# A graph network on one core: units in another order, and h and the last rows turned by DMA

## The chip, the cores and the metric

The kernel runs on one core of a Trainium2 chip. The metric is device time in microseconds of one launch, the median of several executions; lower is better. The profile is of one execution.

## What is computed

Cut to what matters. x has 128 batches of 64 nodes with 256 features, adj the 0/1 links of each batch.

```python
h = relu(layernorm(x))                                  # no affine part
for l in range(3):                                      # three layers, on h
    si, sj = h @ attn_w[l, :256], h @ attn_w[l, 256:]
    scores = leaky(si[:, :, None] + sj[:, None, :] + attn_b[l], 0.2)
    attn = softmax(where(adj + eye > 0, scores, -inf))
    z = layernorm(h + attn @ h) * g1[l] + beta1[l]
    ff = gelu(z @ W1[l] + b1[l]) @ W2[l] + b2[l]        # 256 -> 1024 -> 256
    h = layernorm(z + ff) * g2[l] + beta2[l]
x = x + h
r = relu(layernorm(x))
out = x + r + sum(r @ w.T for w in weights) + take(bias, adj, axis=0).sum(axis=2)
```

## The kernel before, in words

The 8192 rows are 16 groups of 512 rows (four tiles of 128 rows, two batches a tile). One layer of one group is a **unit**, so there are 48 units, and each has a **slot** in which TensorE multiplies its feed-forward part. A slot has eight steps c = 0 to 7, one for each 128 of the 1024 hidden features. In step c `first_product` (L885, six 128x512 matmuls of `ht` with W1) fills a PSUM bank, ScalarE takes the gelu (`act`, L564) and its f16 copy (`act_hi`, L568), VectorE the rest that the copy lost (`act_lo`, L832), and `second_product` (L898) multiplies both with W2 three steps later. Products are of f16 halves, high and low, three to a product, to keep f32 accuracy.

Around the unit `now` of a slot the same program text works on its neighbours: `v` (one slot back) has its tail: `y` and its statistics in step 3, normalized on ScalarE in step 5 (L602), and scaled and shifted on GpSimd into the next layer's input `xs` (L513, L517). `w` (one ahead) has its attention turned (L931) and mixed (L954) in steps 0 and 1, the result `u` and its statistics on VectorE in step 2 (L733, L683), the reciprocal deviation on GpSimd (L451, L453), and is normalized in place to `h` on ScalarE around step 3 (L551, L588). `s` (two ahead) has its dot products `dots_junk` on VectorE in steps 0 and 1 (L710) and its scores in step 3. `e` (three ahead), if it begins a group, has its input normalized and its mask made. A group whose last layer is done goes on as `v`, `a2` and `a3` (one, two and three slots back): x is loaded again (`x_again`, which GpSimd adds to, L478), last statistics and one-hot labels (`onehot`, shown as stage<-adjt_h, L777, 8 of them), counts on TensorE (L1000), then the last rows' product (L977, L979) and `result` (L806).

**Turning.** TensorE needs `h` with features on partitions. In step 5 `turn(h, h_turned)` makes eight f32 transposes (L908) into the two banks `ps_s` and `ps_t`; in step 6 ScalarE copies each bank to f16 (`ht`, L557) and VectorE subtracts that from the bank to have the low half (`ht`, L789). `first_product` of the next slot waits for both. The last rows `last_n` are turned the same way in step 1 of `a3`, with L584 on ScalarE and L723 on VectorE.

**Order.** `Unit` derives layer and group from the slot: four groups make a team, and a turn of 12 slots has layer 0 of four groups, then layer 1, then layer 2. So a group's layers stand four slots apart, and the ends of four groups in four slots in a row, once in 12 slots. The first and the last turn are written out; the two between are a hardware loop. Each engine runs its own program in order, and semaphores tie them together; SyncE issues all DMAs, in order too. In that program `wait_ge` of one DMA holds all those behind it.

Of the kernel before, what the change touches and what calls it, by code (L numbers as in the profile page):

```python
# [36 lines left out]
P = 128  # L37
N = 64
# [12 lines left out]
TEAM = 4  # L51
TURN = L * TEAM
# [7 lines left out]

class Unit:

    def __init__(self, B, j, units):
        self.B, self.j, self.units = B, j, units
        self.fixed = isinstance(B, int)
        self.p = j // TEAM % L

    def there(self):  # L70
# [24 lines left out]


def gnn_block(nc, x, adj, adjt_g, attn_w, attn_b, w1, b1, w2, b2, g1, g1_row, beta1, beta1_row, g2, beta2, wl, lab, out):
# [7 lines left out]
    with ctx:  # L105
# [65 lines left out]
        ht = [sb(f"ht{i}", [P, 2, K, ROWS], F16) for i in range(2)]  # L171
# [17 lines left out]
        rt = sb("rt", [P, 2, K, ROWS], F16)  # L189
# [14 lines left out]
        ps_k = (ps_s, ps_t)  # L204
# [101 lines left out]
        U = G * L  # L306

# [4 lines left out]
        MEASURED_IN = {-3: 1, -2: 2, -1: 3, 5: 12, 7: 13, 10: 14, 11: 15}  # L312
# [4 lines left out]
        def program(eng, body):  # L317
# [26 lines left out]
        def _(sp):  # L344
            def load_columns():
                for tile, row in ((g1_c, g1), (beta1_c, beta1), (b1_c, b1)):
                    sp.dma_start(tile[:, :, :], row).then_inc(columns_in, 16)
# [27 lines left out]
            def body(B, j):  # L375
                e, v, a3 = (Unit(B, j + i, U) for i in (3, -1, -3))
                coming = Unit(B, MEASURED_IN.get(j, -1), U)
                if j == -BEFORE:
                    sp.dma_start(x_in[e.j % 2][:, :, :], x_g[0]).then_inc(x_loaded[e.j % 2], 16)
                if j in MEASURED_IN and coming.there():  # L380
# [3 lines left out]
                    sp.dma_start(x_in[coming.j % 2][:, :, :], x_g[n]).then_inc(x_loaded[coming.j % 2], 16)  # L384
# [14 lines left out]
                if e.fixed and B == 0 and j in W2_SLOTS:  # L399
                    load_w2(W2_SLOTS[j])  # L400
                if e.fixed and B == 0 and j == LAST_MAP_SLOT:
                    load_last_map()
                if v.ends():

                    n = v.group()
                    wait(sp, x_ready, Unit(B, j - 2, U).done(2, 2))
                    sp.dma_start(x_again[:, :, :], x_g[n]).then_inc(x_again_loaded, 16)
                    wait(sp, adjt_h_ready, n)
                    for s in range(2):
                        sp.dma_start(adjt_in[s * N:(s + 1) * N, :], adjt_g[n]).then_inc(adjt_loaded, 16)  # L410
                if a3.ends():
# [5 lines left out]
            program(sp, body)  # L417
# [4 lines left out]
        def _(pool):  # L422
# [32 lines left out]
            def body(B, j):  # L455
# [600 lines left out]
```

## Time and profile before

| | |
|---|---|
| three runs, median (lowest to highest) | 1506.07 us (1505.91 to 1512.93) |
| the profiled execution, its own time | 1507.29 us |
| its span, first to last instruction | 1505.5 us |
| TensorE busy; VectorE busy | 1338.5 us (89%); 1292.6 us (86%) |
| ScalarE busy; GpSimd busy | 1018.9 us (68%); 780.5 us (52%) |
| mean granted TensorE clock | 0.984 of full speed |
| DMA | 8.8% of 16 engines' span |

Busy is the time in which an engine worked on at least one instruction of the kind; shares are of the span. The records of an instruction can overlap the next one's by a few hundredths of a microsecond. PE is TensorE, DVE VectorE, ACT ScalarE, POOL GpSimd, SP SyncE.

### The profile page before, as it was taken

The page shows a single profiled execution, that of the slowest core. Times are in us where ns is not written, and L with a number is a line of the kernel's source. Part 1 is how long each engine was busy: PE and PEld are TensorE (multiplying, and loading weights), DVE is VectorE, ACT ScalarE, POOL GpSimd, SP SyncE. Part 2 cuts the span into 40 slices and gives each one's busy share as a digit, 9 for nine tenths or more (in the row PEclk, how much of TensorE's full clock was granted, in tenths as well). Part 3 has the DMA queues.
Part 4 walks back from the last instruction along what each step waited for, and adds up shares of the span by engine and source line. Part 5 has one row for each costly group of instructions (what it writes and reads, how often), then busy time and mean ns, then how long its engine had stood idle before and what let it go on. Part 6 is the DMA issues. An engine that isn't in the chain of part 4 may idle for free.

```text
span 1505.5 us, 26811 instructions
## 1 busy us (share of the span) xinstructions
PE 1338.5 (89%) x8768; PEld 919.1 (61%) x8768; DVE 1292.6 (86%) x3560; ACT 1018.9 (68%) x1677; POOL 780.5 (52%) x627
## 2 busy tenths in 40 slices
PE   5898888887988999898988999899898899999996
PEld 4566666554655766665655666566565576666653
DVE  6788788789998888788999788787999987878865
ACT  3577767776765776767866567768776677676752
POOL 2444645665543554655655345547655456465643
PEclk9999999999999999999999999999999999999998
DMA  7100100011100100001110010001110000000011
GB/s 252 47 1 1 42 1 1 19 53 40 39 22 15 46 2 1 1 22 32 46 42 22 15 39 1 1 1 39 42 40 33 15 15 1 1 1 22 22 37 62
DMA packets 42331, 42.82 MB, mean 28 GB/s; under 512 B 10800, under 2 KB 38480, under 8 KB 42192
## 3 DMA queue, kind: packets, MB, share of 16 engines
q1 hardware_dynamic: 42192, 41.09, 8.8%
q8 instruction: 73, 1.20, 0.3%
q14 instruction: 66, 0.54, 0.1%
HBM read 32.69 MB, written 8.39 MB: 27 GB/s over the span
## 4 chain that ended last, share of the span: by engine, by line
DVE 41%; ACT 23%; issue 21%; PE 8%; POOL 5%; DMA 1%; DVEq 0%; ACTq 0%; SPq 0%; POOLq 0%
DVE act_lo L832 11%; DVE stats L683 6%; DVE dots_junk L710 5%; ACT y L602 4%; ACT act L564 4%; DVE u L733 3%; DVE stage L777 3%; ACT L564 3%; DVE ht L789 3%; ACT L597 3%; POOL rstd L451 3%; PE ps_h L885 2%; ACT u L588 2%; PE ps_f L898 2%; ACT expd L597 2%
## 5 line engine op out<-in xcount | busy, mean ns | idle before, releaser
L885 PE MATMUL ps_h<-ht,w_hi 128*128 128x512 f16 x1536 | 460.6, 382 | 50.0 <-DVE ht L789 44.0
L898 PE MATMUL ps_f<-w_hi,act_hi 128*128 128x256 f16 x1536 | 422.4, 275 | 42.1 <-DVE y L745 42.0
L564 ACT ACTIVATE act<-ps_h,b_f 128x512 f32<-128x512 f32 x384 | 260.6, 679 | 244.0 <-PE ps_h L885 243.0
L898 PE MATMUL ps_f<-w_lo,act_hi 128*128 128x256 f16 x1536 | 421.8, 275 | 0.0
L898 PE MATMUL ps_f<-w_hi,act_lo 128*128 128x256 f16 x1536 | 421.7, 275 | 0.0
L832 DVE SCALAR_TENSOR_TENSOR act_lo<-act,act_hi 128x512 f16<-128x512 f32 x384 | 330.3, 873 | 12.8 <-ACT act_hi L568 8.2
L885 PE MATMUL ps_h<-ht,w_lo 128*128 128x512 f16 x768 | 292.8, 381 | 0.0
L451 POOL TENSOR_TENSOR rstd<-var,half 128x4 f32<-128x4 f32 x128 | 153.8, 1202 | 259.6 <-DVE neg_mean L693 259.6
L568 ACT ACTIVATE act_hi<-act 128x512 f16<-128x512 f32 x384 | 242.0, 630 | 27.4
L885 PEld LDWEIGHTS ps_h<-ht,w_hi 128*128 128x128 f16 x1536 | 148.7, 98 | 159.4 <-ACT act L564 28.2
L490 POOL TENSOR_TENSOR hb<-u,g_r 128x1024 f32<-128x1024 f32 x48 | 130.7, 2722 | 165.7 <-ACT u L588 165.7
L898 PEld LDWEIGHTS ps_f<-w_hi,act_hi 128*128 128x128 f16 x1536 | 151.1, 98 | 99.7 <-issue 33.2
L898 PEld LDWEIGHTS ps_f<-w_lo,act_hi 128*128 128x128 f16 x1536 | 151.4, 99 | 40.7 <-issue 0.6
L898 PEld LDWEIGHTS ps_f<-w_hi,act_lo 128*128 128x128 f16 x1536 | 151.4, 99 | 18.6
L472 POOL TENSOR_TENSOR diag<-delta,s_ij 128x256 f32<-128x256 f32 x48 | 40.3, 839 | 195.1 <-DVE s_ij L710 192.4
L789 DVE SCALAR_TENSOR_TENSOR ht<-ps_s,ht 128x512 f16<-128x512 f32 x48 | 32.8, 682 | 126.1 <-ACT ht L557 126.1
L551 ACT ACTIVATE u<-u,shift,rstd 128x256 f32<-128x256 f32 x96 | 52.4, 593 | 126.4 <-POOL shift L453 126.4
L885 PEld LDWEIGHTS ps_h<-ht,w_lo 128*128 128x128 f16 x768 | 75.6, 98 | 91.9 <-issue 2.2
L496 POOL TENSOR_TENSOR hb<-hb,c_r 128x1024 f32<-128x1024 f32 x48 | 118.0, 2458 | 0.2
L710 DVE CUSTOM_DVE_ANT_0 dots_junk<-xs,attn_r,attn_b_r 128x256 f32<-128x256 f32 x192 | 105.5, 549 | 2.3 <-issue 2.3
L602 ACT ACTIVATE y<-y,shift,rstd 128x256 f32<-128x256 f32 x192 | 99.0, 586 | 10.0 <-POOL shift L453 10.0
L692 DVE TENSOR_SCALAR var<-mv 128x4 f32<-128x4 f32 x128 | 100.9, 788 | 4.4
(107 smaller groups left out, 2247.1 us busy)
## 6 DMA issues: line engine op xcount, KB each, us to landing
x_in<-in_x SPq DMA_DIRECT2D x16, 512.0 KB, 4.3
stage<-in_x SPq DMA_DIRECT2D x16, 512.0 KB, 4.0
out<-stage SPq DMA_DIRECT2D x32, 256.0 KB, 2.2
stage<-in_w SPq DMA_DIRECT2D x6, 1024.0 KB, 8.7
adjt_in<-in_adj_t SPq DMA_DIRECT2D x32, 128.0 KB, 2.7
adj_in<-in_adj SPq DMA_DIRECT2D x16, 128.0 KB, 3.9
attn_r<-in_attn_w SPq DMA_DIRECT2D x1, 768.0 KB, 5.1
stage<-in_wl SPq DMA_DIRECT2D x1, 512.0 KB, 4.0
```

The lines of the kernel that those rows point to most:

```text
L451: nc.gpsimd.tensor_tensor(rstd[:, ln, :], var[:, ln, :], half[:, :], ALU.pow).then_inc(done, 1)
L490: nc.gpsimd.tensor_tensor(hb[w.j % 2][:, :, :], h[:, :, :], rows_of(g1_r, w.p), ALU.mult).then_inc(hg_ready, 1)
L496: nc.gpsimd.tensor_tensor(hb[w.j % 2][:, :, :], hb[w.j % 2][:, :, :], rows_of(c1_r, w.p), ALU.add).then_inc(hb_ready, 1)
L564: nc.scalar.activation(act32[:, c % RING, :], ps_h[c % 2][:, :], ACT.Gelu, bias=b1_f[:, now.p, c:c + 1], scale=1.0 / (SA * SW)).then_inc(a ...
L568: nc.scalar.activation(act_hi[:, c % RING, :], act32[:, c % RING, :], ACT.Copy, scale=SA).then_inc(act_hi_ready, 1)
L602: nc.scalar.activation(xn[:, r, :], y[:, r, :], ACT.Identity, bias=shift[:, LN_Y, r:r + 1], scale=rstd[:, LN_Y, r:r + 1]).then_inc(xn_read ...
L683: nc.vector.bn_stats(stats[:, ln, r, :], of[:, r, :]).then_inc(done, 1)
L692: nc.vector.tensor_scalar(var[:, ln, :], mv[:, ln, :, 1], eps, scale, ALU.add, ALU.mult).then_inc(var_done, 1)
L710: nc.vector.tensor_tensor_reduce(dots_junk[:, i, :], xs[s.j % 3][:, r, :], attn_r[:, s.p, i, :], 1.0 / SA, attn_b_r[:, s.p:s.p + 1] if i = ...
L832: nc.vector.scalar_tensor_tensor(out=act_lo[:, chunk % RING, :], in0=act32[:, chunk % RING, :], scalar=SA, in1=act_hi[:, chunk % RING, :], ...
L885: mm = nc.tensor.matmul(ps_h[c % 2][:, :], a[:, v.p, k, c * P:(c + 1) * P], ht[v.j % 2][:, b, k, :], start=(k == 0 and n == 0), stop=(k == ...
L898: mm = nc.tensor.matmul(ps_f[r // 2][:, r % 2, :], a[:, c % RING, r * P:(r + 1) * P], b[:, v.p, c, :], start=(c == 0 and r % 2 == 0 and n ...
```

## The change

Three things change together.

1. **Order.** A string gives the layer of each of the 48 slots; the n-th slot with a layer's digit is group n. After 12 slots it runs 2 1 0 2 1 0, so that from slot 15 to slot 36 a group ends every third slot; its layers stand four to six slots apart. The last four groups still end in the last four slots. All 48 slots are written out, and there is no loop. Input buffers come from a table (`x_buffers`), and `off` has five.
2. **The split.** `h` is split before it is turned: in step 4 ScalarE makes `h_hi`, 128x1024 in f16, in one instruction (L619), behind step 4's gelu and before the exponentials; in step 5 VectorE makes `h_lo` (L797) out of `h` and `h_hi`, both in SBUF. `last_n` likewise in `r_hi` (ScalarE, step 2 of `a2`) and `r_lo` (VectorE, step 4 of `a2`, L803).
3. **The turn.** SyncE issues a transposing DMA for each half (L366), 256 KB from SBUF to SBUF, 96 for `h` and 32 for the last rows. TensorE's transposes of `h` and `last_n`, the copies out of `ps_s` and `ps_t` and the waits on these banks are gone.

```diff
-TEAM = 4
-TURN = L * TEAM
+TURN = 12
+OFFS = 5
+ORDER = "000011012120120210210210" "210210210210201021112222"
...
-            for j in range(-BEFORE, TURN):
-                body(0, j)
-            with eng.Fori(1, G // TEAM - 1) as B:
-                for j in range(TURN):
-                    body(B, j)
-            for j in range(TURN + AFTER):
-                body(G // TEAM - 1, j)
+            for j in range(-BEFORE, U + AFTER):
+                body(j)
...
+            def turn(to, of, done):
+                sp.dma_start_transpose(to.rearrange("p r k i -> p (r k) i"), of[:, :, :].rearrange("p r d -> p (r d)")).then_inc(done, 16)
...
+                if w.there():
+                    sp.wait_ge(h_hi_ready, w.done(1, 1))
+                    wait(sp, hidden, upto(v, C))
+                    turn(ht[w.j % 2][:, 0, :, :, :], h_hi, ht_in)
+                    sp.wait_ge(h_lo_ready, w.done(1, 1))
+                    turn(ht[w.j % 2][:, 1, :, :, :], h_lo, ht_in)
+                if a2.ends():
+                    sp.wait_ge(r_lo_ready, g + 1)
+                    turn(rt[:, 0, :, :, :], r_hi, rt_in)
+                    turn(rt[:, 1, :, :, :], r_lo, rt_in)
...
-                    if c == 6 and w.there():
-                        for k in range(K):
-                            act.wait_ge(h_turned, w.done(K, k + 1))
-                            nc.scalar.activation(ht[w.j % 2][:, 0, k, :], ps_k[k][:, :], ACT.Copy, scale=SA).then_inc(ht_hi_ready, 1)
+                    if c == 4 and w.there():
+                        wait(act, ht_in, w.done(32))
+                        act.wait_ge(h_ready, w.done(R, R))
+                        nc.scalar.activation(h_hi[:, :, :], h[:, :, :], ACT.Copy, scale=SA).then_inc(h_hi_ready, 1)
...
+                    if c == 5 and w.there():
+                        wait(dve, ht_in, w.done(32))
+                        dve.wait_ge(h_hi_ready, w.done(1, 1))
+                        nc.vector.scalar_tensor_tensor(out=h_lo[:, :, :], in0=h[:, :, :], scalar=SA, in1=h_hi[:, :, :],
+                                                       op0=ALU.mult, op1=ALU.subtract).then_inc(h_lo_ready, 1)
...
-                            pe.wait_ge(ht_hi_ready, now.done(K, K))
-                            pe.wait_ge(ht_lo_ready, now.done(K, K))
+                            pe.wait_ge(ht_in, now.done(32, 32))
...
-                    if c == 5 and w.there():
-                        pe.wait_ge(h_ready, w.done(R, R))
-                        turn(h, h_turned)
```

**The second half of a slot on ScalarE.** Before, in a slot without a group's end:

```order
L564 ACTIVATE act<-ps_h,b_f 128x512
L568 ACTIVATE act_hi<-act 128x512
L597 ACT_TABLE_LOAD
L597 ACTIVATE expd<-shifted,ln_sp 64x4x64 x2
L564 ACT_TABLE_LOAD
L564 ACTIVATE act<-ps_h,b_f 128x512
L568 ACTIVATE act_hi<-act 128x512
L602 ACTIVATE y<-y,shift,rstd 128x256 x4
L557 ACTIVATE ht<-ps_s 128x512
L557 ACTIVATE ht<-ps_t 128x512
L564 ACTIVATE act<-ps_h,b_f 128x512
```

And now, from the same gelu of step 4 to that of step 6:

```order
L595 ACTIVATE act<-ps_h,b_f 128x512
L599 ACTIVATE act_hi<-act 128x512
L619 ACTIVATE h_hi<-u 128x1024
L627 ACT_TABLE_LOAD
L627 ACTIVATE expd<-shifted,ln_sp 64x4x64 x2
L595 ACT_TABLE_LOAD
L595 ACTIVATE act<-ps_h,b_f 128x512
L599 ACTIVATE act_hi<-act 128x512
L632 ACTIVATE y<-y,shift,rstd 128x256 x4
L595 ACTIVATE act<-ps_h,b_f 128x512
```

Two copies behind the normalization of `y` are gone, and one of twice the width (`h_hi`, named u by its buffer) stands ahead of the exponentials.

**The end of a slot on VectorE, where a group two slots back has ended (`a2`).** Before, in a turn's first slot with a group in `a2` and in `a3`:

```order
L773 CAST adjt_h<-adjt_in 128x512
L777 TENSOR_SCALAR stage<-adjt_h,labels 128x512 x4
L796 TENSOR_TENSOR adj_f<-adj_in,delta 128x256
L799 TENSOR_SCALAR off<-adj_f 128x256
L806 SCALAR_TENSOR_TENSOR stage_0<-ps_a,x_1 128x512
L832 SCALAR_TENSOR_TENSOR act_lo<-act,act_hi 128x512
L777 TENSOR_SCALAR stage<-adjt_h,labels 128x512 x4
L782 TENSOR_REDUCE row_sum<-expd 128x4
L784 RECIPROCAL inv_sum<-row_sum 128x4
L789 SCALAR_TENSOR_TENSOR ht<-ps_s,ht 128x512
L789 SCALAR_TENSOR_TENSOR ht<-ps_t,ht 128x512
L806 SCALAR_TENSOR_TENSOR stage_0<-ps_a,x_1 128x512
```

And now, in a slot of the three that repeat:

```order
L803 TENSOR_TENSOR r_lo<-stage_0,r_hi 128x1024
L862 SCALAR_TENSOR_TENSOR act_lo<-act,act_hi 128x512
L797 SCALAR_TENSOR_TENSOR h_lo<-u,h_hi 128x1024
L810 CAST adjt_h<-adjt_in 128x512
L814 TENSOR_SCALAR stage<-adjt_h,labels 128x512 x4
L826 TENSOR_TENSOR adj_f<-adj_in,delta 128x256
L829 TENSOR_SCALAR off<-adj_f 128x256
L862 SCALAR_TENSOR_TENSOR act_lo<-act,act_hi 128x512
L814 TENSOR_SCALAR stage<-adjt_h,labels 128x512 x4
L819 TENSOR_REDUCE row_sum<-expd 128x4
L821 RECIPROCAL inv_sum<-row_sum 128x4
L862 SCALAR_TENSOR_TENSOR act_lo<-act,act_hi 128x512 x2
```

The two `ht` are gone and nothing of `a3` stands here any more; `h_lo` and `r_lo` have come in ahead of the one-hot labels.

**SyncE over two slots of the three.** Nothing but loads and stores stood here before. Now:

```order
L407 DMA x_in<-in_x 128x4x256
L430 DMA stage_1<-in_x 128x4x256
L433 DMA adjt_in<-in_adj_t 64x512 x2
L366 DMA_TRANSPOSE ht<-h_hi 128x8x128
L366 DMA_TRANSPOSE ht<-h_lo 128x8x128
L412 DMA adj_in<-in_adj 128x4x64
L366 DMA_TRANSPOSE ht<-h_hi 128x8x128
L366 DMA_TRANSPOSE ht<-h_lo 128x8x128
L366 DMA_TRANSPOSE rt<-r_hi 128x8x128
L366 DMA_TRANSPOSE rt<-r_lo 128x8x128
```

The turns stand behind the slot's loads in the one queue, and those of the last rows behind those of `h`.

## Rows read from the trace of the kernel before

**Rows 1.** The page: its span, and busy time, share and instructions of each engine.

```profile
span 1505.5 us, 26811 instructions
...
PE 1338.5 (89%) x8768; PEld 919.1 (61%) x8768; DVE 1292.6 (86%) x3560; ACT 1018.9 (68%) x1677; POOL 780.5 (52%) x627
```

**Rows 2.** Busy time by stretch: start:end, us; engines' busy us (x instructions), clock, DMA share, GB/s.

```profile
506.12:867.90 361.78, 328.18 (x2170) 223.96 (x2169) 318.82 (x873) 251.40 (x417) 191.32 (x152) 0.98 0.08 23
893.57:920.41 26.84, 24.66 (x168) 17.19 (x167) 22.57 (x62) 19.11 (x32) 14.13 (x12) 1.00 0.01 2
1001.88:1029.64 27.76, 24.86 (x168) 17.09 (x167) 23.42 (x72) 19.10 (x32) 14.13 (x12) 1.00 0.00 1
1276.29:1302.84 26.55, 24.62 (x169) 17.23 (x168) 22.48 (x62) 19.15 (x31) 14.78 (x12) 1.00 0.00 1
1195.53:1224.61 29.08, 29.08 (x204) 20.58 (x203) 23.20 (x61) 20.82 (x35) 13.98 (x11) 1.00 0.06 19
1056.49:1090.09 33.60, 29.11 (x176) 18.95 (x175) 33.12 (x87) 23.31 (x41) 21.06 (x17) 0.90 0.15 44
```

**Rows 3.** The waits over the span: who waited for what, us in total, times, longest.

```profile
ACT u L551 <- POOL shift L453: 126.4, 47, 7.5
DVE ht L789 <- ACT ht L557: 126.1, 34, 4.0
```

**Rows 4.** Timeline, ScalarE, an ordinary slot: start us, us, engine, line, out<-in.

```profile
1287.87 1.09 ACT L551 ACTIVATE u<-u,shift,rstd 128x256 f32<-128x256 f32 x2 [2.91 <-POOL shift L453]
...
1291.79 0.63 ACT L568 ACTIVATE act_hi<-act 128x512 f16<-128x512 f32 x1
...
1297.34 2.06 ACT L602 ACTIVATE y<-y,shift,rstd 128x256 f32<-128x256 f32 x4
1299.30 0.57 ACT L557 ACTIVATE ht<-ps_s 128x512 f16<-128x512 f32 x1
...
1300.26 0.67 ACT L564 ACTIVATE act<-ps_h,b_f 128x512 f32<-128x512 f32 x1
```

**Rows 5.** Timeline, VectorE, the same slot.

```profile
1274.56 2.36 DVE L832 SCALAR_TENSOR_TENSOR act_lo<-act,act_hi 128x512 f16<-128x512 f32 x2
1276.85 1.49 DVE L710 CUSTOM_DVE_ANT_0 dots_junk<-xs,attn_r,attn_b_r 128x256 f32<-128x256 f32 x1
...
1278.27 0.41 DVE L710 CUSTOM_DVE_ANT_0 dots_junk<-xs,attn_r 128x256 f32<-128x256 f32 x1
...
1299.91 0.69 DVE L789 SCALAR_TENSOR_TENSOR ht<-ps_s,ht 128x512 f16<-128x512 f32 x1 [3.77 <-ACT ht L557]
```

**Rows 6.** Timeline, GpSimd, the same slot.

```profile
1276.45 1.60 POOL L517 TENSOR_TENSOR xs<-xs,beta_r 128x512 f32<-128x512 f32 x1
```

**Rows 7.** Durations by line, VectorE: ns min/median/max, first and last start, forms.

```profile
L832 DVE SCALAR_TENSOR_TENSOR act_lo<-act,act_hi x384: 673/684/2872, 57.7 to 1464.2; 128x512 f16<-128x512 f32 x192
L789 DVE SCALAR_TENSOR_TENSOR ht<-ps_s,ht x48: 657/692/692, 50.9 to 1433.4; 128x512 f16<-128x512 f32 x48
L659 DVE SCALAR_TENSOR_TENSOR w_lo<-stage,w_hi x6: 1216/1754/2292, 31.0 to 273.8; 128x1024 f16<-128x1024 f32 x6
```

**Rows 8.** Timeline, TensorE, the turn of h in the same slot.

```profile
1292.40 0.60 PE L908 MATMUL ps_s<-ident,u 128*128 128x128 f32 x4
1292.84 0.60 PE L908 MATMUL ps_t<-ident,u 128*128 128x128 f32 x4
```

**Rows 9.** The page's DMA issues: KB each, median us from issue to landing.

```profile
out<-stage SPq DMA_DIRECT2D x32, 256.0 KB, 2.2
...
adjt_in<-in_adj_t SPq DMA_DIRECT2D x32, 128.0 KB, 2.7
adj_in<-in_adj SPq DMA_DIRECT2D x16, 128.0 KB, 3.9
```

**Rows 10.** Timeline, VectorE, a heavy slot.

```profile
1062.99 2.27 DVE L832 SCALAR_TENSOR_TENSOR act_lo<-act,act_hi 128x512 f16<-128x512 f32 x1
...
1088.26 1.39 DVE L683 BATCH_NORM_STATS2 stats<-x_in 128x6 f32<-128x256 f32 x4
```

More of the change, by code:

```diff
@@ L170, in gnn_block @@
         h = u
-        ht = [sb(f"ht{i}", [P, 2, K, ROWS], F16) for i in range(2)]
+        h_hi = sb("h_hi", [P, R, D], F16)
+        h_lo = sb("h_lo", [P, R, D], F16)
+        ht = [sb(f"ht{i}", [P, 2, R, K, P], F16) for i in range(2)]
         hb = [sb(f"hb{i}", [P, R, D]) for i in range(2)]
@@ L716, in body @@
                         dve.wait_ge(x_ready, a2.done(2, 2))
-                        statistics(LN_LAST, x2[a2.j % 2], last_stats)
-                    if c == 1 and a3.ends():
-                        g = a3.group()
-                        for k in range(K):
-                            dve.wait_ge(rt_hi_ready, g * K + k + 1)
-                            nc.vector.tensor_tensor(rt[:, 1, k, :], ps_k[k][:, :], rt[:, 0, k, :], ALU.subtract).then_inc(rt_lo_ready, 1)
+                        statistics(LN_LAST, x2[a2.group() % 2], last_stats)
                     mix_step = c == 2 and w.there()
@@ L766, in body @@
                         statistics(LN_Y, y, y_stats)
+                    if c == 5 and w.there():
[3 more added lines that the diff above has]
+                                                       op0=ALU.mult, op1=ALU.subtract).then_inc(h_lo_ready, 1)
+                    if c == (4 if now.there() else 7) and a2.ends():
+                        g = a2.group()
+                        wait(dve, rt_in, g * 32)
+                        dve.wait_ge(r_hi_ready, g + 1)
+                        nc.vector.tensor_tensor(r_lo[:, :, :], last_n, r_hi[:, :, :], ALU.subtract).then_inc(r_lo_ready, 1)
                     if c in (5, 6) and a2.ends():
@@ L932, in body @@
                         mm.then_inc(p_turned, 1)
-                    if c == 1 and a3.ends():
-                        g = a3.group()
-                        pe.wait_ge(last_norm, g * R + R)
-                        wait(pe, ht_lo_ready, upto(now, K))
-                        wait(pe, pt_ready, upto(w, 1))
-                        turn(last_n, r_turned)
                     if c == 1 and w.there():
@@ L959, in body @@
                         pe.wait_ge(diag_ready, s.done(1, 1))
-                        wait(pe, ht_lo_ready, upto(now, K))
-                        if a3.ends():
-                            pe.wait_ge(rt_lo_ready, a3.group() * K + K)
+                        wait(pe, scored, s.done(R))
                         nc.tensor.matmul(ps_s[:, 0:R * N], blocks[:, :], diag[:, :, :].rearrange("p r n -> p (r n)"),
```

201 lines of the change are left out of this document (100 added, 101 removed).

## The prediction

> **What bounds the kernel now.** I read the page first, then the busy times by slot, the waits, and last the timelines of one slot on three engines. The page shows TensorE busy 89% of the span and VectorE 86% [rows 1]: two engines near full, and neither is full in the mean, so the limit has to be looked for by slot. I put the slot's edge at its first gelu on ScalarE. An ordinary slot, in which no group ends, is 26.55 us where the program is written out and 26.84 in the loop, with 24.6 us of TensorE, 22.5 of VectorE and 19.2 of ScalarE [rows 2]. No engine is full. A turn of 12 slots takes 361.8 us, 39.7 more than twelve ordinary loop slots (322.1), so each group's begin and end cost 9.9 us. There are two kinds of such slots: in the one of 29.08 us TensorE is busy all the time (last rows' turn and product), in the one of 33.60 VectorE for 33.1 (one-hot labels, statistics) [rows 2].
>
> The ordinary slot is set by a ring of engines. ScalarE gets the reciprocal deviation of `u` at 1287.87, after 2.91 us of idle time, and then works without a gap to the end of step 6's `act_hi` near 1301.6 (gelu and copy from 1300.26) [rows 4]: 13.7 us. One slot earlier that moment is 1275.05. From it VectorE runs two `act_lo`, the dot products, `u` and its statistics, and GpSimd the deviation, to 1287.87: 12.8 us [rows 5]. The two make 26.55. The idle time that the change aims at is VectorE's 3.77 us ahead of the low half of `ht` [rows 5], 126.1 us over the span; ScalarE's wait for GpSimd is as large, 126.4 [rows 3]. The first lies beside ScalarE's gapless run, so its end gives back only what then moves on the ring.
>
> **The change, part by part.** The sum is made against the profiled execution's own 1507.3 us (span 1505.5 and 1.8 around it); the median of the runs is 1.2 lower. The bound for "no difference" is 0.5%, 7.5 us.
>
> *ScalarE's part of the ring.* Two copies of `ht` go: they hold the engine from 1299.30 to 1300.26, 0.96 us. One `h_hi` of the same elements comes, with one start in place of two and SBUF in place of PSUM as source; bounds 0.96 and 1.2 (twice the 0.57), I take 1.06. So the run gets 0.1 longer. It comes ahead of `y`'s normalization (1297.34), which with GpSimd's four operations behind it is 1.0 later [rows 4].
>
> *VectorE's part.* Of the two `act_lo` (2.36 us together, at 1274.56) the first now is done before ScalarE's step 6, as nothing holds VectorE there: up to 1.2 off the ring. Against it: both are slow because GpSimd works on `xs` until 1278.05 [rows 6]. Alone, `act_lo` takes 0.68 [rows 7]; the dot product beside GpSimd 1.49 and the next, when GpSimd is done, 0.41 [rows 5]. With GpSimd 1.0 later, one more dot product falls under it, 1.1. Net 0.1 off, between 1.1 off and 1.2 on. An ordinary slot should be 26.65 (25.5 to 27.8): 22 written-out slots lose 0.1, 24 former loop slots win 0.19. **-2.4 us.**
>
> *TensorE.* Eight transposes leave a slot, two groups of four 0.44 apart [rows 8]: 0.87 us. TensorE has 1.9 us to spare in the ordinary slot, so there it is worth nothing, and would be worth 0.87 only where TensorE is full.
>
> *The low halves.* Two VectorE operations out of PSUM go, 0.69 at the longest in 48 cases, 1.3 in all. `h_lo` of 128x1024 reads two operands from SBUF, as the weights' `w_lo` of the same size does: 1.22 to 2.29 us [rows 7]. It hides in the 3.77 + 1.3 us now free; in a slot where VectorE is full it does not.
> The rows show that two-SBUF operations can be held long: `act_lo` 0.67 at the least, 2.87 at the most, `ht` from PSUM never [rows 7]. [...]
>
> *Slots with a begin or an end.* Every third slot is now of each kind.
> a2: the slot of 33.60 carried also the input's statistics (1.39 and 0.6 of aggregates) and one `act_lo` held by GpSimd's x_again addition (2.27, 1.6 over 0.68) [rows 10]; these move to another slot. With 1.3 of `ht` off, 1.2 for `h_lo`, 1.2 for `r_lo` and one operation more that is held (1.6, as there): 33.6 - 2.0 - 1.6 - 1.3 + 1.2 + 1.2 + 1.6 = 32.7, or 6.05 over 26.65. Bounds: 31.1, nothing held, and 34.9, both new ones at 2.3.
> a3: 29.08 less two turns of 0.87 is 27.3, 0.7 over.
> v: the slot with the next input's statistics cost 27.76 against 26.84, 0.9 [rows 2], and half of the 1.6 for x_again: 1.7.
> Together 8.45 a group against 9.9, 1.45 less, for the twelve groups that end before the last four: **-17.4 us.**
>
> *The transposing DMAs.* No row shows one. From below: a plain store of 256 KB lands 2.2 us after its issue. A transposed row of 128 f16 values is 256 bytes, 1024 such rows a DMA; `adj_in` has 512 pieces of 256 bytes and takes 3.9 us, `adjt_in` the same 128 KB in 64 long ones 2.7 [rows 9]. Small pieces cost 1.2 us for 512, 2.4 for 1024, so 4.6 with the 2.2; from above twice `adj_in`, 7.8. I take 4.6, as it is built from the nearest pieces. How much is free? `h_hi` starts at 1292.4 [rows 4], is done at 1293.5, `h_lo` between 1294.7 and 1296.5. TensorE needs it when the old low half came, 1301.2 [rows 5], and VectorE's `u` would notice it about 1 us later. So 5.7 us are free at the worst and a DMA of 4.6 is hidden. The high half has 1.2 us or more of lead. What covers it is ScalarE's run from step 4 to 6; were the slot 2 us shorter, it would show.
> Ahead of the first slot and behind the last nothing hides a turn. Before, 0.87 on TensorE, 1.1 on ScalarE, 1.3 on VectorE; now 1.1, 1.2 and 4.6: 3.6 us more at each end. **+7.2 us.**
> SyncE: the turn waits behind the slot's loads, which wait for things done in the slot before; the stores behind it wait for step 6 anyway. Nothing.
>
> Sum: 1507.3 - 2.4 - 17.4 + 7.2 = 1494.7 us, by the median 1493.5. I predict **1493 us**, 0.9% faster.
>
> **The rivals.**
> *A. The ring gets shorter.* If the second dot product isn't caught under GpSimd, an ordinary slot is 25.6: another 1.0 in 46 slots, 46 us, 1447 us. For it: VectorE has 4 us idle that it loses entirely. Against: the 1.49 and 2.36 of operations under GpSimd [rows 5].
> *B. The turn comes late (slower).* TensorE, in order, waits for `ht_in` at step 0 and everything behind it in its queue waits too: second products of the old unit, the attention's turn and mix. It decides from a DMA of about 6 us up, where SyncE's issue and landing no longer end by 1302.2. At the upper end, 7.8, the low half of 1296.5 lands at 1304.3, 2.1 us late: 48 x 2.1 = 101 us, 1594 us. If the low half's DMA in addition were served only after the high half's, both of 7.8 from 1293.5 on, landing would be at 1309.1, 6.9 late, 331 us, 1824. For it: two queued DMAs a slot where now there are nearly none. Against: all DMAs of 256 KB and less land within 3.9 us.
> A page has a price for this. The Trainium skill (VectorE: DVE Perf Modes, The three transpose paths) gives 1309 ns for one 128x128 block of 2 bytes through the DMA and 390 ns through TensorE; eight blocks would be an estimated 10.5 us, 4.8 us late in each of 48 slots, about 1723 us. No trace here bears it out or refutes it.
> *C. The lock gets worse (slower).* If `act_lo` of step 6 and two dot products are held by GpSimd, and `h_lo` in turn holds GpSimd's `hb` and so moves `xs` back by half a microsecond more, an ordinary slot is 27.3: 0.65 x 46 = 30 us, 1523 us. For it: two new operations with two SBUF operands. Against: VectorE's spare time in the second half.
> *D. The order brings nothing:* the a2 slot at 34.9 gives 2.2 x 12 = 26 us back, 1519 us; it goes with C.
>
> **How the numbers follow.** My forecast 0.45 (its own range 1475 to 1512), A 0.25, B 0.17, C and D 0.13. Of the forecast's 0.45, 0.28 lie under 1498.5, 0.14 within 7.5 us of 1506 and 0.03 above. A is all faster (0.24; 0.01 the same). B 0.02 the same and 0.15 slower; C and D 0.02 and 0.11. Faster 0.52, the same 0.19, slower 0.29. The range is from 1435, somewhat beyond A, to 1565, which takes in C and D and the weak part of B; what is left out is the strong part of B (0.12) and a ring shorter than A (0.06).
>
> **What would show it.** Right: ordinary steps with VectorE no longer waiting for `ht`, and ScalarE's gapless run unchanged with `h_hi` of 1.06 us in it; PE's first product not waiting for a DMA; DMA_TRANSPOSE landing in 4 to 5.5 us; a period of three slots near 88.4 us, of which the one with the labels is 32.7. A: three slots near 85.4. B: PE waiting for a DMA at every slot's first product, tens of microseconds in total, and TensorE's mean clock lower. C: means above 1.5 us for `h_lo` and above 0.8 for the dot products. The forecast is wrong if the turns land later than 6 us, or if the a2 slot stays above 34.

## The result, and the profile after

Slower: 1557.45 us median of four runs (1554.13 to 1559.00) against 1507.56 for the kernel before on the same chip, a ratio of 1.0334 with a 95% interval of 1.0313 to 1.0355. That is 50 us more, where 13 fewer had been forecast. The profiled execution took 1558.15 us, its span 1556.4, at a mean granted TensorE clock of 0.946 (0.984 before).

First the page of the kernel after, its busy times, which answer to [rows 1].

```profile
span 1556.4 us, 24540 instructions
...
PE 1310.0 (84%) x8256; PEld 869.3 (56%) x8256; DVE 1352.3 (87%) x3496; ACT 1020.3 (66%) x1613; POOL 805.8 (52%) x627
```

TensorE lost its 512 transposes and 28.5 us of work, as meant. VectorE executes 64 instructions fewer and is busy 59.7 us longer. So some of its instructions have become slow, and the groups by line say which. First one group of the kernel before, with its durations (ns min/median/max), then the groups of the kernel after (busy us, mean ns of one, idle time ahead and its releaser).

```profile
L777 DVE TENSOR_SCALAR stage<-adjt_h,labels 128x512 f16<-128x512 f16 x128 | 61.4, 540 | 0.6
...
L777 DVE TENSOR_SCALAR stage<-adjt_h,labels x128: 337/348/2471, 353.0 to 1492.4; 128x512 f16<-128x512 f16 x128
```

```profile
L862 DVE SCALAR_TENSOR_TENSOR act_lo<-act,act_hi 128x512 f16<-128x512 f32 x384 | 338.9, 885 | 110.9 <-ACT act_hi L599 107.1
...
L814 DVE TENSOR_SCALAR stage<-adjt_h,labels 128x512 f16<-128x512 f16 x128 | 102.3, 859 | 0.6
...
L797 DVE SCALAR_TENSOR_TENSOR h_lo<-u,h_hi 128x1024 f16<-128x1024 f32 x48 | 59.5, 1240 | 6.5 <-ACT h_hi L619 5.3
...
L814 DVE TENSOR_SCALAR stage<-adjt_h,labels x128: 336/348/2434, 355.8 to 1538.6; 128x512 f16<-128x512 f16 x128
```

The same 128 one-hot labels take 102.3 us where they took 61.4: 40.9 of VectorE's 59.7 more. `h_lo`, which I had feared, is 1.24 us in the mean, nearly its least. `act_lo` costs 8.6 us more over the span.

The stretches are those of slots 32, 33 and 34, edges at the first gelu; the columns are those of [rows 2].

```profile
1024.96:1064.14 39.18, 27.15 (x167) 17.10 (x165) 38.21 (x105) 24.34 (x41) 21.05 (x18) 0.91 0.19 41
1064.14:1091.46 27.32, 27.32 (x188) 18.84 (x187) 22.73 (x54) 19.73 (x31) 11.76 (x10) 1.00 0.28 45
1091.46:1118.19 26.73, 24.25 (x162) 16.33 (x161) 26.10 (x64) 21.02 (x35) 18.47 (x15) 1.00 0.27 70
```

Three slots, three limits. In the label slot (`a2`) VectorE is busy 38.2 of 39.2 us. In the next (`a3`) TensorE is full for all of 27.3. In the third (`v`) VectorE has 26.1 of 26.7, and it is short all the same. The pattern repeats from slot 12 to slot 42: the eleven label slots are 39.0 to 40.6 us (mean 39.6), the `a3` slots 27.3 each, the `v` slots 26.4 in the mean. Together 93.3 us where I had 88.4 (32.7, 27.3 and 28.35).

Inside that label slot, VectorE's timeline in steps 4 to 6, and GpSimd's beside it (start us, us, what).

```profile
1045.29 1.21 DVE L803 TENSOR_TENSOR r_lo<-stage,r_hi 128x1024 f16<-128x1024 f32 x1
1046.42 0.68 DVE L862 SCALAR_TENSOR_TENSOR act_lo<-act,act_hi 128x512 f16<-128x512 f32 x1
1047.02 1.21 DVE L797 SCALAR_TENSOR_TENSOR h_lo<-u,h_hi 128x1024 f16<-128x1024 f32 x1
1048.16 0.41 DVE L810 CAST adjt_h<-adjt_in 128x512 f16<-128x512 int32 x1
1048.61 6.20 DVE L814 TENSOR_SCALAR stage<-adjt_h,labels 128x512 f16<-128x512 f16 x4
1054.73 0.41 DVE L826 TENSOR_TENSOR adj_f<-adj_in,delta 128x256 f32<-128x256 int32 x1
1055.18 1.24 DVE L829 TENSOR_SCALAR off<-adj_f 128x256 f32<-128x256 f32 x1
1056.34 0.68 DVE L862 SCALAR_TENSOR_TENSOR act_lo<-act,act_hi 128x512 f16<-128x512 f32 x1
1056.94 1.13 DVE L814 TENSOR_SCALAR stage<-adjt_h,labels 128x512 f16<-128x512 f16 x4
```

```profile
1048.25 2.53 POOL L532 TENSOR_TENSOR hb<-hb,c_r 128x1024 f32<-128x1024 f32 x1
1050.74 1.31 POOL L549 TENSOR_TENSOR xs<-y,g_r 128x512 f32<-128x512 f32 x1
1052.13 1.27 POOL L553 TENSOR_TENSOR xs<-xs,beta_r 128x512 f32<-128x512 f32 x1
1053.35 1.31 POOL L549 TENSOR_TENSOR xs<-y,g_r 128x512 f32<-128x512 f32 x1
1054.74 1.52 POOL L553 TENSOR_TENSOR xs<-xs,beta_r 128x512 f32<-128x512 f32 x1
```

Four labels take 6.20 us here, and the next four 1.13. Beside the slow ones GpSimd works without a gap, on four instructions that end near 1050.8, 1052.1, 1053.4 and 1054.7: four labels, four GpSimd instructions. The fifth catches `off`, 1.24 us (0.29 in the last experiment, where nothing runs beside it). `r_lo` and `h_lo`, two operands each, started before these four and ran at their least, 1.21 us; beside `h_lo` it was GpSimd's `shift` (L489) that took 0.85 us, where 0.20 is its median over the span. The Trainium skill (SBUF — State Buffer, Who interferes with whom) says that a tensor_scalar can run in a mode that uses both of VectorE's ports and then contends with GpSimd, whichever starts first keeping the shared pair for a whole instruction. The trace agrees, 0.34 us at the least and 2.43 at the most for one label.

What TensorE does meanwhile (an L1004 is a count that needs all labels), then the waits over the span.

```profile
1050.08 0.38 PE L915 MATMUL ps_h<-ht,w_lo 128*128 128x512 f16 x1
1058.12 3.27 PE L1004 MATMUL ps_a<-stage,pick 128*48 128x512 f16 x8 [7.66 <-DVE stage L814]
```

```profile
PE ps_a L1004 <- DVE stage L814: 93.0, 13, 7.7
...
PE ps_f L928 <- DVE y L771: 53.2, 32, 3.4
```

TensorE stands still for up to 7.7 us in each of 13 slots with labels, 93.0 us in all, and then works for a while at the lower of its clock levels, 1.2 in place of 2.4 GHz: its granted clock is 0.57 in the mean from 1058.1 to 1061.4, while the counts run, and 1.00 from there to the slot's end; for the whole slot it is 0.91.

The transposing DMAs last, from the page's issues (x count, median us to landing).

```profile
ht<-h_hi SPq DMA_TRANSPOSE x48, 3.1
```

Both halves land in 3.1 us (3.0 at the least, 5.2 at the most). TensorE's waits for them over the span:

```profile
PE ps_a L989 <- DMA rt<-r_lo: 12.7, 2, 8.1
...
PE ps_h L915 <- DMA ht<-h_lo: 5.9, 1, 5.9
```

One first product waited, 5.9 us in the very first slot, and the last rows' product twice, 8.1 and 4.6 us at 1533.6 and 1546.2, in the tail behind the last slot's second products. Everywhere between, the turn is hidden.

### The profile page after: what moved, and what is told of

Its sections match the earlier page's. It is cut to its first block, busy times and chain, and to the rows that moved or that the text cites. A ratio compares the mean times of both kernels' runs of the same rounds, so it can differ in the third digit from the quotient of the medians.

```text
span 1556.4 us, 24540 instructions
## 1 busy us (share of the span) xinstructions
PE 1310.0 (84%) x8256; PEld 869.3 (56%) x8256; DVE 1352.3 (87%) x3496; ACT 1020.3 (66%) x1613; POOL 805.8 (52%) x627
## 4 chain that ended last, share of the span: by engine, by line
DVE 35%; ACT 25%; PE 22%; issue 10%; POOL 3%; DMA 2%; SPq 0%; ACTq 0%; DVEq 0%; POOLq 0%
DVE dots_junk L743 8%; PE ps_f L928 8%; PE ps_h L915 7%; DVE act_lo L862 6%; DVE stage L814 6%; ACT act L595 6%; ACT y L632 4%; DVE stats L716 4%; DVE u L759 3%; ACT h_hi L619 3%; PE ps_a L1004 3%; ACT L595 3%; ACT L627 3%; PE ps_a L989 2%; POOL rstd L487 2%
## 5 line engine op out<-in xcount | busy, mean ns | idle before, releaser
L928 PE MATMUL ps_f<-w_hi,act_hi 128*128 128x256 f16 x1536 | 425.5, 277 | 57.7 <-DVE y L771 53.2
L862 DVE SCALAR_TENSOR_TENSOR act_lo<-act,act_hi 128x512 f16<-128x512 f32 x384 | 338.9, 885 | 110.9 <-ACT act_hi L599 107.1
L487 POOL TENSOR_TENSOR rstd<-var,half 128x4 f32<-128x4 f32 x128 | 159.1, 1243 | 289.2 <-DVE neg_mean L726 289.2
L526 POOL TENSOR_TENSOR hb<-u,g_r 128x1024 f32<-128x1024 f32 x48 | 126.4, 2634 | 165.0 <-ACT u L613 165.0
L1004 PE MATMUL ps_a<-stage,pick 128*48 128x512 f16 x112 | 48.0, 606 | 93.0 <-DVE stage L814 93.0
L532 POOL TENSOR_TENSOR hb<-hb,c_r 128x1024 f32<-128x1024 f32 x48 | 125.9, 2623 | 0.2
L743 DVE CUSTOM_DVE_ANT_0 dots_junk<-xs,attn_r,attn_b_r 128x256 f32<-128x256 f32 x192 | 114.5, 596 | 0.0
L549 POOL TENSOR_TENSOR xs<-y,g_r 128x512 f32<-128x512 f32 x64 | 91.7, 1433 | 34.8 <-ACT y L632 34.8
L743 DVE CUSTOM_DVE_ANT_0 dots_junk<-xs,attn_r 128x256 f32<-128x256 f32 x192 | 107.0, 557 | 0.0
```

What stands on the lines that cost most here:

```text
L487: nc.gpsimd.tensor_tensor(rstd[:, ln, :], var[:, ln, :], half[:, :], ALU.pow).then_inc(done, 1)
L526: nc.gpsimd.tensor_tensor(hb[w.j % 2][:, :, :], h[:, :, :], rows_of(g1_r, w.p), ALU.mult).then_inc(hg_ready, 1)
L532: nc.gpsimd.tensor_tensor(hb[w.j % 2][:, :, :], hb[w.j % 2][:, :, :], rows_of(c1_r, w.p), ALU.add).then_inc(hb_ready, 1)
L549: nc.gpsimd.tensor_tensor(to[:, half_rows, :], xn[:, half_rows, :], rows_of(g2_r, v.p, 2), ALU.mult).then_inc(xg_ready, 1)
L743: nc.vector.tensor_tensor_reduce(dots_junk[:, i, :], xs[X_OF[s.j]][:, r, :], attn_r[:, s.p, i, :], 1.0 / SA, attn_b_r[:, s.p:s.p + 1] if i ...
L862: nc.vector.scalar_tensor_tensor(out=act_lo[:, chunk % RING, :], in0=act32[:, chunk % RING, :], scalar=SA, in1=act_hi[:, chunk % RING, :], ...
```

## The experiments

**Theory 1** in all of them is that the labels are held by GpSimd. It first said that `r_lo` and `h_lo`, which stand ahead of the labels now, pushed them under GpSimd's work. The rivals: that the turn by DMA costs by itself, that the order does, or that VectorE's amount of work in the label slots does. Medians and ratios are each against runs of the kernel before on the same chip, in three rounds.

**One part of the change alone, labels in their old place.** Three kernels undo parts of it.

e1, the order undone, split and DMA turn kept:

```diff
-ORDER = "000011012120120210210210" "210210210210201021112222"
+ORDER = "000011112222" * 4
```

> The DMA turn alone: the kernel after with the order of before (four groups a team), all 48 slots written out. Theory 1 (the low halves h_lo and r_lo stand ahead of the one-hot labels on VectorE and push them under GpSimd's additions, where each of the first four is held for one GpSimd instruction): the labels' slots are as long as in the kernel after or longer, the mean of a label instruction stays above 0.7 us, and the time is 1530 to 1580 us. Rival 1 (the new order itself costs, because each a2 slot stands alone and TensorE waits in it for the labels): here the heavy slots are those of before, and ordinary slots of 26.3 us or less give 1470 to 1500 us.

Measured: 1527.11 us, ratio 1.0107 (1.0083 to 1.0131), 3 us below theory 1's range and far above the rival's. A label takes 0.69 us in the mean, and the first label slot of a repeated turn 41.5 to 41.8 us. An ordinary slot is 26.8 us.

e2, the order kept, the turn undone: TensorE's transposes, the copies to `ht` and `rt` and their waits are back as in the kernel before, `h_hi`, `h_lo`, `r_hi`, `r_lo` and the transposing DMAs gone.

```diff
-                    if c == 5 and w.there():
-                        wait(dve, ht_in, w.done(32))
-                        dve.wait_ge(h_hi_ready, w.done(1, 1))
-                        nc.vector.scalar_tensor_tensor(out=h_lo[:, :, :], in0=h[:, :, :], scalar=SA, in1=h_hi[:, :, :],
...
+                    if c == 5 and w.there():
+                        pe.wait_ge(h_ready, w.done(R, R))
...
+                        turn(h, h_turned)
```

> The order alone: the new order, written out, with h and the last rows turned by TensorE and split out of PSUM as before. Theory 1: nothing of 2.4 us stands ahead of the labels, so they run at 0.35 to 0.5 us each, the label slot falls from 39.5 to about 31, the a3 slot is 29.1 (TensorE full, with two turns), the third 26.5 to 27.5; three slots 87 in place of 93, time 1475 to 1500 us. Rival 1: the label slot stays near 37 or more and the time above 1540.

Measured: 1512.92 us (1509.88 to 1522.19), ratio 1.0036 (1.0012 to 1.0061), between the two forecasts. Label slots 33.6 to 38.4, `a3` 29.1, `v` 25.6 in the mean. VectorE's labels in slot 32:

```profile
1030.03 1.14 DVE L793 TENSOR_SCALAR stage<-adjt_h,labels 128x512 f16<-128x512 f16 x4
1034.39 5.30 DVE L793 TENSOR_SCALAR stage<-adjt_h,labels 128x512 f16<-128x512 f16 x4
```

e3, both undone, which leaves the kernel before without its hardware loop:

```diff
-            with eng.Fori(1, G // TEAM - 1) as B:
-                for j in range(TURN):
-                    body(B, j)
+            for j in range(-BEFORE, U + AFTER):
+                body(j)
```

> The kernel before with nothing changed but that all 48 slots are written out (TensorE's turn, team order, five mask buffers). Both theories: 24 slots lose the loop's 0.3 us each, 1495 to 1502 us; if the loop costs or brings more, the other runs have to be read against this one.

Measured: 1502.53 us, ratio 0.9961 (0.9944 to 0.9978); an ordinary slot 26.6.

What follows: writing the loop out gives 6 us (1508.61 for the kernel before on the same chip). On that base the DMA turn alone costs 24.6 us, the order alone 10.4, the two together 54.9, which is 20 more than their sum. They share something. And e2 damages the first form of theory 1: nothing of `r_lo` or `h_lo` is there, and four labels are held all the same, 5.30 us, now the last four. Over the span the labels take 65.7 us in e3, 80.8 with the DMA turn alone (e1), 96.0 with the order alone (e2), 102.3 with both. Either part puts more of them under GpSimd, and the order more than the turn.

How long the labels are held is not yet how long the slot is. In e2 the slots 12, 15 and 35, in which no group begins, take 33.6 to 33.7 us with 8.0 us of labels; the slots 17 to 32 with a begin in them take 37.6 to 38.4 with 5.9 to 6.9.

The kernel before, too, has four held labels at the end of one slot in each repeated turn. Two lines of its slot 25, which I had not read (first the stretch, then VectorE's labels in it):

```profile
798.38:838.82 40.44, 34.29 (x212) 22.11 (x211) 39.65 (x102) 22.67 (x39) 19.34 (x17) 0.92 0.04 14
```

```profile
822.08 1.14 DVE L777 TENSOR_SCALAR stage<-adjt_h,labels 128x512 f16<-128x512 f16 x4
825.91 5.30 DVE L777 TENSOR_SCALAR stage<-adjt_h,labels 128x512 f16<-128x512 f16 x4
```

In a turn of the kernel before, the eight label records of the four groups sum to 3.8, 2.8, 2.8 and 6.9 us (records overlap a little). In the first three of these slots `v` has ended too; in the second and third (of the turn from slot 34) GpSimd's scaling waits 5.14 and 5.06 us for VectorE's `result` by its timeline, and the labels pass ahead of it. In the fourth `v` goes on to its next layer, `xs` is scaled at once, and the labels are held. In the new order all twelve label slots from 10 to 42 are of the fourth kind. That kind is not the only one: in slot 10 of the kernel before and in slot 34 of e3 `v` has ended, no `result` stands in the way, GpSimd's `x` is scaled at once, and the labels take 6.9 us in slots of 38.5 and 40.5.

**e4, the low halves moved behind the labels.** `h_lo` stands behind the first four labels, `r_lo` behind the last four.

```diff
-                    if c == (4 if now.there() else 7) and a2.ends():
+                    if c == (6 if now.there() else 7) and a2.ends():
...
                         nc.vector.tensor_tensor(r_lo[:, :, :], last_n, r_hi[:, :, :], ALU.subtract).then_inc(r_lo_ready, 1)
```

> The kernel after with h_lo moved behind the first four labels (step 5) and r_lo behind the last four (step 6). Theory 1: the first four labels again fall where GpSimd is in its power operation and take 1.2 us in place of 6.2, the label slot is 34 to 36 us, 16 such slots give 1480 to 1510 us; h_lo is 1.6 us later and its DMA of 3.1 us still lands before the next first product. Rival 1, or the hold merely moving to h_lo and r_lo: 1535 us or more.

Measured: 1533.91 us, ratio 1.0142 (1.0102 to 1.0182): 23.5 us back, but not the 1480 to 1510 that theory 1 asked for. The labels over the span (busy us, mean ns):

```profile
L803 DVE TENSOR_SCALAR stage<-adjt_h,labels 128x512 f16<-128x512 f16 x128 | 91.4, 775 | 0.6
```

They are still held, 4.9 to 8.0 us a group by the sum of the records (slots 10 to 42), where the kernel after has 6.7 to 8.9: in slot 32 the first four run earlier and free, and three of the last four meet `xs`. So the place of the low halves decides which labels are held, not whether. The first form of theory 1 fell here; what stayed is that the labels are held wherever they stand beside GpSimd's additions.

**e5 and e6, the labels moved out of GpSimd's way.** In e5 all eight are in step 1, ahead of `u`, when GpSimd has little to do (nothing of it runs beside them in slot 32); in e6 in step 3 behind the scores.

```diff
-                    if c in (5, 6) and a2.ends():
+                    if c == 1 and a2.ends():
...
-                        for l in range(LABELS // 4) if c == 5 else range(LABELS // 4, LABELS // 2):
+                        for l in range(LABELS // 2):
```

> The kernel after with all eight one-hot labels moved from steps 5 and 6 to step 1 on VectorE, where GpSimd has nothing to do. Theory 1 (labels held by GpSimd): the eight take 0.35 us each, 2.7 us in place of 7.3, and put 2.7 on the ring of engines, but the second half of the slot loses 7.3 to 8 us of label time and TensorE's wait for them; the label slot falls from 39.5 to 32 to 34, 16 slots give 1440 to 1475 us. Rival 2 (VectorE simply has too much work in this slot, held or not): the slot falls only by the held 4.6 us or less, 1485 to 1520 us.

> The kernel after with all eight labels in step 3, behind the scores and off the ring. Theory 1: GpSimd starts hb about 1.5 us after the labels begin, so one label is held for 2.6 us; label slot 33 to 36, 1460 to 1500 us, somewhat slower than with step 1. Rival 2: as for step 1, 1485 to 1520.

Measured: e5 1486.78 us, ratio 0.9861 (0.9844 to 0.9877); e6 1487.41, 0.9863 (0.9847 to 0.9880). One moved block of eight instructions turns 3.3% slower into 1.4% faster. The page's group of labels in e5 (against 102.3 us, 859 ns), its label slot, and TensorE's wait that has grown (from 53.2, 32 times, 3.4 at the most):

```profile
L760 DVE TENSOR_SCALAR stage<-adjt_h,labels 128x512 f16<-128x512 f16 x128 | 35.1, 348 | 0.6
```

```profile
978.79:1012.69 33.90, 27.98 (x167) 17.65 (x165) 33.16 (x89) 24.44 (x40) 19.54 (x16) 0.90 0.22 47
```

```profile
PE ps_f L928 <- DVE y L783: 91.5, 32, 6.2
```

All labels run at 0.35 us up to slot 46, and the label slots to 42 are 32.7 to 34.4. (In e6 one of eight is held, 2.45 us in slot 32, as expected.) VectorE still fills them. The slots came out as theory 1 said, the time did not: 1486.8 lies above its 1440 to 1475 and inside the 1485 to 1520 of rival 2. The forecast took 16 slots, and 12 became shorter, by 6.0 us each, about the 71 us gained. So these two runs alone do not refute rival 2; e12 below does. TensorE's wait has moved from the labels to `y` in step 3, and the clock is again 0.90 in the slot.

**e7, e8 and e11, the parts of the change again, with the labels in step 1.** They are e2, e3 and e1 with the edit of e5. e7:

> The order alone (TensorE's turn), with all labels in step 1. Theory 1: label slot from 38 to about 31, the others 29.1 and 25.3 as before, 85.4 us for three slots in place of 92: 1425 to 1450 us. If the low halves of the DMA turn cost what the runs so far say, this is faster than the same labels with the DMA turn by 5 to 25 us. Rival 2: 1475 or more.

e8:

> The team order and TensorE's turn, written out, with all labels in step 1. Theory 1: in the team order only half of the label slots have held labels (6.9 us against 2.8), so there is less to gain, about 4 us in six to eight slots: 1465 to 1485 us. If the order itself is the better one once no label is held, the new order with the same labels is faster than this by 20 us or more; if the team order hides TensorE's last product beside VectorE's labels, this is as fast or faster.

e11:

> The missing corner: the DMA turn in the team order, labels in step 1. With labels held by nobody, the DMA turn gave -7 us in the new order. If that gain is TensorE's 1.75 us in the a3 slots that stand alone (16 there, 3 here) less 0.25 us of every ordinary slot, here it costs: 1507 + 10, 1510 to 1530 us. If the turn's value is the same in both orders: 1500 us.

Measured: e7 1494.05 us, ratio 0.9913 (0.9897 to 0.9930); e8 1506.79, 0.9994 (0.9984 to 1.0003); e11 1501.38, 0.9969 (0.9953 to 0.9985). e7 and e8 missed theory 1's ranges, both too slow, and e7 is slower than e5, not faster; e11 met its second case. Medians of all eight combinations, us:

| order, turn | labels in steps 5 and 6 | labels in step 1 |
|---|---|---|
| teams, by TensorE | 1502.5 (e3) | 1506.8 (e8) |
| teams, by DMA | 1527.1 (e1) | 1501.4 (e11) |
| new, by TensorE | 1512.9 (e2) | 1494.1 (e7) |
| new, by DMA | 1557.5 (the change) | 1486.8 (e5) |

In the left column either part costs: the DMA turn 24.6 and 44.6 us, the order 10.4 and 30.4. In the right one either gains: the DMA turn 5.4 and 7.3, the order 12.7 and 14.6, and they add up within 2 us. The runs are of different chips, on which the kernel before took 1506.7 to 1508.6, so differences of 2 us are not to be read. Moving the labels by itself gives nothing to the kernel before (e8 against e3, 4.3 slower): from slot 34 to 37 the first and fourth label slots become shorter (40.5 to 36.5, 37.3 to 33.8), the second and third longer (31.2 to 36.5, 35.4 to 37.3), 144 us either way. So neither part is bad; what is bad is each of them with the labels where they were.

**e9 and e10, the share of the clock.** Matmuls whose result nobody reads fill TensorE's waits in the label slots: in e9 (with e5's labels) 24 ahead of the wait for `y`; in e10 (the change as it is) 14 there and 32 ahead of the wait for the labels.

```diff
+            def fill(v, n):
+                for i in range(n):
+                    nc.tensor.matmul(ps_t[:, :], w1_hi[:, v.p, 0, 0:P], ht[v.j % 2][:, 0, :, 0, :], start=True, stop=True)
...
+                        if now.there():
+                            fill(now, FILL[1])
                         pe.wait_ge(onehot_ready, g * 2 + 2)
```

> The kernel of e5 (new order, DMA turn, labels in step 1) with 24 matmuls of 128x512 more in each label slot, whose results nobody reads, on TensorE just ahead of the first second product, where it waits 5.7 us for y. Theory 2 (the wait lets TensorE's granted clock fall to half for 3.4 to 6.8 us, and the slot pays for it): with 5.2 us of that wait filled the clock stays at full, the following second product takes 1.3 in place of 2.7 us and the first product 1.3 in place of 2.5, label slots go from 33.4 to 31, time 1440 to 1465 us. Rival: the slot is VectorE's and ScalarE's, TensorE's slower pieces are covered by it; 1480 to 1495 us.

> The kernel after with such idle matmuls, 14 in step 3 and 32 in step 7 of each label slot, ahead of TensorE's waits for y (3.3 us) and for the labels (7.7 us). Theory 2: the counts' eight matmuls take 1.8 in place of 3.3 to 3.6 us and what follows runs at full clock; label slots go from 39.5 to 37 or less, 1515 to 1530 us. Rival: 1550 to 1560 us.

Measured: e9 1481.15 us, ratio 0.9831 (0.9814 to 0.9847), clock 0.984; e10 1538.86, 1.0216 (1.0199 to 1.0233), clock 0.993. In e10 TensorE's waits for the labels are nearly filled (5.9 us left of 93.0) and the labels are as slow as in the change: its label slots are 37.5 us in the mean against 39.6, 2.1 less in each of 12, its last slot is 7.5 longer, and 18.6 us are gained in all. Both e10's 1515 to 1530 and its rival's 1550 to 1560 were missed. In e9 the label slots come to 32.3 to 33.0, 0.8 us less each, and its last slot is 5.5 us longer, as the fill there delays the tail. That is why 1440 to 1465 was missed and the rival's 1480 to 1495 met: the fall of the clock follows the stall, and it is the smaller part of the cost. e9 is the fastest version that computes the whole reference, 1.7% under the kernel before.

**e12, GpSimd made short instead.** The labels and everything else on VectorE stay as in the change; in label slots GpSimd's addition to `hb` and its scaling and shifting of `xs` touch 8 of 256 columns. That leaves most of these sums out, so its output is not the reference's; only its time is of use.

```diff
+                    cols = slice(0, 8 if a2.ends() else D)
-                    nc.gpsimd.tensor_tensor(hb[w.j % 2][:, :, :], hb[w.j % 2][:, :, :], rows_of(c1_r, w.p), ALU.add).then_inc(hb_ready, 1)
+                    nc.gpsimd.tensor_tensor(hb[w.j % 2][:, :, cols], hb[w.j % 2][:, :, cols], rows_of(c1_r, w.p)[:, :, cols], ALU.add).then_inc(hb_ready, 1)
...
+                        cols = slice(0, 8 if a2.ends() and v.p < L - 1 else D)
-                        nc.gpsimd.tensor_tensor(to[:, half_rows, :], xn[:, half_rows, :], rows_of(g2_r, v.p, 2), ALU.mult).then_inc(xg_ready, 1)
+                        nc.gpsimd.tensor_tensor(to[:, half_rows, cols], xn[:, half_rows, cols], rows_of(g2_r, v.p, 2)[:, :, cols], ALU.mult).then_inc(xg_ready, 1)
```

> The kernel after, with GpSimd's addition to hb and its scaling of xs cut in the label slots to 8 of each tile's 256 columns; this leaves most of those additions and scalings out, and the order, VectorE's instructions and the DMA turn stay as they are. Theory 1 (the eight label instructions are held, one GpSimd instruction each, because r_lo and h_lo ahead of them put them under GpSimd's additions): labels 0.35 to 0.5 us each in their old places, label slots 33 to 34 us instead of 39 to 40.6, TensorE's wait for labels of 7.7 us gone, total 1455 to 1480 us. Rival (VectorE's amount of work in those slots, or the order of units by itself, makes them long): label slots of 37 us or more, total 1535 us or more.

Measured: 1456.45 us, ratio 0.9653 (0.9637 to 0.9669). VectorE's timeline in slot 32, then the slot:

```profile
983.72 1.21 DVE L799 SCALAR_TENSOR_TENSOR h_lo<-u,h_hi 128x1024 f16<-128x1024 f32 x1
984.85 0.41 DVE L812 CAST adjt_h<-adjt_in 128x512 f16<-128x512 int32 x1
985.30 1.14 DVE L816 TENSOR_SCALAR stage<-adjt_h,labels 128x512 f16<-128x512 f16 x4
986.36 0.41 DVE L828 TENSOR_TENSOR adj_f<-adj_in,delta 128x256 f32<-128x256 int32 x1
986.81 0.29 DVE L831 TENSOR_SCALAR off<-adj_f 128x256 f32<-128x256 f32 x1
```

```profile
961.65:993.47 31.82, 25.79 (x167) 16.71 (x165) 31.34 (x100) 24.33 (x41) 14.27 (x17) 1.00 0.23 50
```

The same instructions in the same order on VectorE, and the slot is 31.8 us where it was 39.2, 101 us less over the span. This is theory 1 without its first form: GpSimd's instructions hold them. A result that came late could not do it, as a label's own duration falls, not a wait ahead of it. VectorE's amount of work does not make the slot 39 us long, though it still fills what is left: with the labels and `off` free the mean label slot is 31.4 us, within the 31.1 to 34.9 of the forecast. It is more than the labels alone: VectorE's 38.21 fall to 31.34, of which the labels are 5.1 and `off` 0.95, the rest other operations that no longer wait, and TensorE's wait and clock go with them.

## Why the prediction was wrong

**The step that failed is the `a2` slot.** I put it at 32.7 us (31.1 to 34.9); it was 39.0 to 40.6. I built it from the 33.60 of [rows 2] and from [rows 10], the first of the four label slots of a turn, as if it stood for all. The other three behind it are 32.6, 35.5 and 37.3 us, and in the turn before 34.3, 35.8 and 40.4. The fourth is the only one whose neighbour `v` goes on to another layer, and the new order makes the label slots from 10 to 42 like it. I moved the input's statistics and the `x_again` addition out of the slot in the sum, and did not ask what GpSimd does there instead. I allowed one more held operation, 1.6 us. Against the slot of 33.60 that the sum started from, the labels of slot 32 take 7.8 us for 3.8 and `off` 1.24 for 2.33, net 2.9 of the 6.9 us by which the mean slot missed 32.7. The granted clock was as low there (0.90 and 0.91), so it is not the difference. The rest goes with TensorE's wait for the labels and was not taken apart; with the labels and `off` free the slot is 31.4 (e12). I had also named the hold as a matter of two SBUF operands, so the labels, with one, were not on my list, though the trace of before had them at 540 ns in the mean and 337 at the least.

**The size adds up.** A group cost 93.3 us in three slots for 88.4. Times 12 that is 59 us, and 1494.7 + 59 = 1554, against 1558.15 in the profiled execution.

**Rivals.** C and D named the right resource and the slower side, but on other instructions (`h_lo`, dot products) and at less than half the price: C was 30 us over the forecast, the result 64. `h_lo` took 1.24 us in the mean and the dot products 0.60 and 0.56, below C's 1.5 and 0.8; in e4, where `h_lo` stands behind the labels, it does hold GpSimd's `hb`, 3.92 us for 2.53 in slot 32. B is refuted: the turns land in 3.1 us, not 4.6, and nothing in the middle waits for them. The 4.6 was built on small pieces costing 1.2 us for 512, and that reading does not stand: `adj_in`'s 512 pieces land in 3.9 us in the kernel before, 2.7 in the kernel after and 4.8 in e2, and `adjt_in`'s long ones in 2.7, 3.9 and 4.3. The eight blocks' estimate of 10.5 us from the Trainium skill (VectorE: DVE Perf Modes, The three transpose paths) is not what this DMA does; here the measurement decides. A did not come either: the two slots without an end in the kernel after's middle, 40 and 44, are 26.1 us, where it asked for 25.6.

**What held.** The `a3` slot is 27.3 as forecast, TensorE full, less two turns of 0.87. An ordinary slot is 26.8 with the DMA turn against 26.55 without (e1, e3), 0.25 more; forecast was 0.1 more. That term was added up wrongly: ScalarE 0.1 longer and VectorE 0.1 shorter leave 26.55, not 26.65, which is 4.6 us over 46 slots. VectorE no longer waits for `ht`, and that gave the ordinary slot nothing, as argued. The `v` slot was sized too long, 28.35 for 26.4: the slots with the input's statistics in them, 19 and 22, take 26.1 and 26.35. Of the ends, the first slot is 0.9 us longer and the last two together are 9.0 longer, where the sum had 7.2.

**With the labels out of the way the forecast is nearly met** in e5, which is another program than the one forecast: label slots 33.6 in the mean for 32.7, three slots 87.6 us for 88.4, 1486.8 us in total against 1493.

**What stays open.** Of the DMA turn's 44.6 us in the new order, the labels' busy time explains little (96.0 to 102.3 us). The hold moves from the last four labels to the first, ahead of `off`, and TensorE's wait for the labels grows from 55.6 to 93.0 us; e4, which moves the low halves back, returns 23.5. How the rest divides between the order of holds, the clock and the ends was not separated. Nor was why e2's label slots with a group's begin in them are 4 us longer than those without, with less time in the labels.

## What to carry to other kernels

When units are reordered, an average slot does not travel: list each slot's neighbours before and after, find in the trace a slot with exactly the neighbours that the new order makes, and take its length. Where a kernel's slots of one kind differ (32.6 to 40.4 here in the repeated turns), find out why before using any of them. Compare an instruction's mean with its least for every VectorE group beside GpSimd work, not only for those with two operands; short ones in a row are the worst, since each can wait for a whole GpSimd instruction. Moving eight of them to a quiet step was worth 71 us here.

## What was not expected of the hardware

A label of 0.34 us took 1.35 to 2.32 us in slot 32, each ending just behind one of GpSimd's instructions, while GpSimd's own four, 2.53 and 1.27 to 1.31 us, show next to no delay (2.35 and 1.26 are the least over the span): four short instructions beside four long ones alternate one for one. An f16 turn of 512x256 from SBUF to SBUF lands in 3.1 us by DMA, 0.7 over a plain store of the same 256 KB at 2.4, though issuing each holds SyncE for 1.23 us. And cutting GpSimd's work, on an engine busy 52% of the span, was worth 101 us in a kernel whose TensorE and VectorE are the full ones.
